# Attention normalizer: a broadcast by DMA becomes a broadcast by matmul

### Which function is being tuned?

```python
q = jnp.concatenate([q_content, q_rope], axis=-1)      # 16 heads, 96 features
k = jnp.concatenate([k_content, k_rope], axis=-1)
scores = jnp.einsum('bhqd,bhkd->bhqk', q, k) * scale
scores = jnp.where(causal[None, None], scores, jnp.float32(-jnp.inf))
attn = jax.nn.softmax(scores, axis=-1)
out = jnp.einsum('bhqk,bhkd->bhqd', attn, v)           # v: 64 features a head
...
return out @ W_o
```

### Which lines change?

The DMA that spread the reciprocals goes. In its place TensorE multiplies a row of ones by the row of reciprocals, in fp32 and in two halves of 512 queries, both into the second bank of P3, and ScalarE copies each half to SBUF. The second matmul waits for the first copy. The spread tile shrinks from two buffers to one.

```diff
-    bcn_sb = ar.alloc("bcn_sb", [64, 2048], F32)
+    bcn_sb = ar.alloc("bcn_sb", [64, 1024], F32)
...
-        src_b = vap(rec_row, base, [(0, 64), (1, 1024)])
-        tbc = p.ydma(lambda e, src_b=src_b, j=j: e.dma_start(
-            out=bcn_sb[0:64, j * 1024:(j + 1) * 1024], in_=src_b),
-            waits=rcs + [bcn_free[j]], chain=f"bcn{j}")
-        be = [tbc]
-        rec_war[j] = tbc
+        bb = bank_of(P3, 512)
+        be = []
+        bms = []
+        for half2 in range(2):
+            bm = p.t(lambda e, half2=half2, base=base: e.matmul(
+                P3[0:64, 512:1024], ones_row[0:1, 0:64],
+                rec_row[0:1, base + half2 * 512: base + (half2 + 1) * 512],
+                start=True, stop=True), waits=[rcs[half2]] + pw_waits([bb]))
+            pw_done([bb], bm)
+            bms.append(bm)
+            bev = p.s(lambda e, half2=half2: e.copy(
+                out=bcn_sb[0:64, half2 * 512:(half2 + 1) * 512],
+                in_=P3[0:64, 512:1024]), waits=[bm, bcn_free[0]])
+            pr_done([bb], bev)
+            be.append(bev)
+        rec_war[j] = bms[-1]
...
-            in1=bcn_sb[0:64, j * 1024:(j + 1) * 1024], op=ALU.mult), waits=be)
-        bcn_free[j] = nt
+            in1=bcn_sb[0:64, 0:1024], op=ALU.mult), waits=be)
+        bcn_free[0] = nt
```

More of the change, by code:

```diff
@@ L930, in mla_emit_pv @@
         return tok
-    bcn_free = [None, None]
+    bcn_free = [None]
     rec_i = [0]
@@ L957, in mla_emit_norm @@
         ot_off = oj * 1024
-        src_b = vap(rec_row, base, [(0, 64), (1, 1024)])
-        tbc = p.ydma(lambda e, src_b=src_b, j=j: e.dma_start(
-            out=bcn_sb[0:64, j * 1024:(j + 1) * 1024], in_=src_b),
-            waits=rcs + [bcn_free[j]], chain=f"bcn{j}")
-        be = [tbc]
-        rec_war[j] = tbc
-        nt = p.v(lambda e, h=h, pa=pa, ot_off=ot_off, j=j: e.tensor_tensor(
+        bb = bank_of(P3, 512)
[14 more added lines that the diff above has]
+        rec_war[j] = bms[-1]
+        nt = p.v(lambda e, h=h, pa=pa, ot_off=ot_off: e.tensor_tensor(
             out=attnT[(h % 2) * 64:(h % 2) * 64 + 64,
```

### Where does the old version spend its time?

One profiled execution on the slowest core, in us unless ns is written; L12 is line 12 of the kernel. 1 busy time (PEld: TensorE's weight loads), 2 busy tenths in 40 slices (PEclk: granted clock), 3 DMA queues, 4 the chain that ended last, 5 costly groups with the idle time before them and its releaser, 6 DMA issues.

```text
span 3905.8 us, 40830 instructions; the slowest of 8 cores (3889.9 to 3905.8 us)
## 1 busy us (share of the span) xinstructions
PE 2661.7 (68%) x12016; PEld 1162.2 (30%) x12016; DVE 1243.6 (32%) x2606; ACT 1383.6 (35%) x2273; POOL 216.7 (6%) x208
## 2 busy tenths in 40 slices
PE   2476665455456777888478887886887839779742
PEld 1131122122122334443133333333444214334311
DVE  5457740000001474443701100175443531001112
ACT  1101326556553256771123033046774113113110
POOL 0000000000000230000000000030000000000030
PEclk9986787777778875557689998995555969889865
DMA  2401234544543300000083183110000045155134
GB/s 67 81 1 44 63 65 36 31 28 36 31 28 52 97 1 1 1 1 11 0 116 49 19 106 57 34 21 1 1 1 12 0 61 84 28 73 73 28 115 143
DMA packets 119899, 165.91 MB, mean 42 GB/s; under 512 B 32090, under 2 KB 84956, under 8 KB 118666
## 3 DMA queue, kind: packets, MB, share of 16 engines
q0 software_dynamic: 86624, 82.83, 15.1%
q1 hardware_dynamic: 33068, 80.47, 12.8%
HBM read 208.35 MB, written 29.36 MB: 61 GB/s over the span
## 4 chain that ended last, share of the span: by engine, by line
PE 49%; DMA 17%; DVE 14%; ACT 10%; issue 8%; POOL 1%; SPq 1%; DVEq 0%; ACTq 0%; POOLq 0%
PE P L1692 8%; PE P L1634 7%; PE P L1626 7%; DMA bcn_sb<-rec_row 5%; PE P L505 4%; PE P L873 4%; PE P L921 4%; ACT pn L1335 3%; DVE misc L1331 3%; DMA w1a<-w 2%; DMA w2b<-w 2%; PE P L1358 2%; DMA x_ld<-x 2%; PE P L1389 2%; PE P L1493 2%
## 5 line engine op out<-in xcount | busy, mean ns | idle before, releaser
L1626 PE MATMUL P<-hln,w1a 128*128 128x512 bf16 (+1 forms) x1408 | 339.4, 385 | 158.0 <-DMA w1a<-w 157.8
L887 ACT ACTIVATE ptb<-P,misc 128x1024 bf16<-128x1024 f32 (+7 forms) x384 | 319.8, 864 | 274.0 <-PE P L873 244.2
L921 PE MATMUL P<-ptb,v 128*65 128x512 bf16 (+3 forms) x640 | 213.1, 402 | 248.5 <-DVE attnT L964 248.3
L1634 PE MATMUL P<-hln,w1g 128*128 128x512 bf16 (+1 forms) x1408 | 334.4, 380 | 10.2 <-DMA w1g<-w 8.7
L1645 ACT ACTIVATE asc<-P,lt_g 128x512 bf16<-128x512 f32 (+1 forms) x176 | 120.9, 687 | 555.2 <-PE P L1626 287.9
L1659 DVE TENSOR_TENSOR mid<-asc,glu 128x512 bf16<-128x512 bf16 (+1 forms) x176 | 74.9, 425 | 657.2 <-ACT glu L1652 657.2
L873 PE MATMUL P<-qh,kh 96*128 96x512 bf16 (+3 forms) x640 | 209.5, 397 | 76.4 <-ACT ptb L887 65.0
L964 DVE TENSOR_TENSOR attnT<-P,bcn_sb 64x1024 bf16<-64x1024 f32 x32 | 38.9, 1217 | 647.6 <-DMA bcn_sb<-rec_row 647.6
L1626 PEld LDWEIGHTS P<-hln,w1a 128*128 128x128 bf16 (+1 forms) x1408 | 138.4, 99 | 331.7 <-issue 171.2
L1692 PE MATMUL P<-mid,w2a 128*128 128x512 bf16 x704 | 172.3, 396 | 88.5 <-DMA w2b<-w 88.5
L1343 ACT ACTIVATE pz<-pn,misc 128x640 bf16<-128x640 bf16 (+4 forms) x256 | 194.9, 761 | 98.5 <-DVE misc L1340 93.0
(11 more groups left out here) (201 smaller groups left out, 3532.4 us busy)
## 6 DMA issues: line engine op xcount, KB each, us to landing
w1a<-w POOLq DMA_DIRECT2D x16, 1024.0 KB, 11.2
w1g<-w POOLq DMA_DIRECT2D x16, 1024.0 KB, 15.9
w2a<-w POOLq DMA_DIRECT2D x4, 2816.0 KB, 21.5
w2b<-w POOLq DMA_DIRECT2D x4, 2560.0 KB, 18.9
xstage<-x SPq DMA_DIRECT2D x16, 512.0 KB, 3.3
bcn_sb<-rec_row SPq DMA_DIRECT2D x32, 256.0 KB, 11.0
s_scratch<-s_stage SPq DMA_DIRECT2D x32, 256.0 KB, 2.4
s_ld<-s_scratch SPq DMA_DIRECT2D x8, 1024.0 KB, 5.9
```

What stands on the lines that cost most here:

```text
L887: ex = p.s(lambda e, pt=pt, off=off, lspan=lspan, pb=pb: e.activation(out=pt_sb[pb][:, 0:lspan], in_=pt[:, off:off + lspan], func=AF.Exp, ...
L921: stop=stop, h=h, ot_off=ot_off: e.matmul(P1[0:65, ot_off + lo: ot_off + lo + n], v65[:, kc * 1040 + h * 65: kc * 1040 + h * 65 + 65], pt_ ...
L1626: sla=sla, hlo=hlo, w1a=w1a: e.matmul(sla[0][0:wdt, sla[1]:sla[1] + 512], w1a[jj][:, k * gw + mi * 128: k * gw + mi * 128 + wdt], hln[:, k ...
L1634: slg=slg, hlo=hlo, w1g=w1g: e.matmul(slg[0][0:wdt, slg[1]:slg[1] + 512], w1g[jj][:, k * gw + mi * 128: k * gw + mi * 128 + wdt], hln[:, k ...
```

### What were the times without the change?

| what | value |
|---|---|
| time, median of 2 runs | 3929.33 us (3905.4 and 3953.25) |
| profiled execution | 3907.32 us, span 3905.8 us |
| attention loop, 564 to 1235 us: span | 671 us |
| TensorE, ScalarE, VectorE busy in it | 336.89, 384.09, 38.24 us |
| spread of the reciprocals, issue to landing | 11.0 us, 32 times |
| granted TensorE clock, 730 to 745 us | 0.57 |
| the same, 745 to 749 us | 0.50 |
| the same, 749 to 757 us | 1.00 |
| both engines busy in 749 to 757 us (8 us) | TensorE 7.91, ScalarE 7.97 us |

### What did the forecast say?

TensorE and ScalarE nearly fill the attention loop, with TensorE standing still once a head. Gains of 77 to 113 us less losses of 60 to 90 us, leaned to 30 us off 3905 us, gave 3878 us, range 3832 to 3925 us.

### Did it help?

The kernel now needs 0.9% less time.

| | before | after |
|---|---|---|
| time, median | 3906.72 us (17 runs) | 3869.44 us (18 runs) |
| ratio to before, 95% interval | | 0.991 (0.9886 to 0.9934) |
| attention loop on core 5 | 549.6 to 1236.3 us, 686.7 us | 540.0 to 1191.8 us, 651.8 us |

The kernel is 0.9% faster, about 35 us. The loop is measured here from TensorE's first score matmul to its first matmul of the output projection. On core 5 it lost 34.9 us, as much as the median time did. The other cores agree: the loop took 685.4 to 688.7 us on all eight before, and 651.8 to 653.6 us on cores 4 to 7 after. Outside the loop the program did not change, and there core 5 lost another 22 us between these two executions. That part took it between 3165 and 3219 us in the profiled executions of all six kernels of this document, so the loop is the better measure.

What follows compares the result with a forecast made beforehand.

Steps and rivals of the forecast that it cites:

- The prediction's sum: Attention loop: gain at 17 waited-for ends less loss at 15 head ends, from 53 us gained to 13 us lost.
- The lean: Attention loop: shorter standstills may spare some of the 0.50 clock after them, so 30 us off 3905 us.
- The waited-for ends: Pass 0 of each head and the loop's last pass: TensorE resumes 4.5 to 6.6 us sooner, 17 times, 77 to 113 us.
- The hidden ends: Fifteen head ends whose DMA was hidden: exponentials come 4 to 6 us later, costing 60 to 90 us.
- The price of the fp32 matmul: Each broadcast matmul on TensorE: two records of 1.06 us each, so one costs 2.1 us.
- the opposite scenario: Both fp32 matmuls at half clock everywhere: exposed chain gains 41 us, hidden ends lose 105 us, kernel about 3970 us.
- The clock behind the standstill: After TensorE's standstills in the loop: shorter standstills may spare some of the 0.50 clock; no separate size given.
- The rival that the kernel gains because 32 transfers of 256 KB are gone: All 32 pass ends: gain spread evenly; near 3885 us with exposed ends alone, 3888 us with hidden alone; no chance given.

### Why was the prediction right, and which term was mis-sized?

The main cause, shown. The matmul broadcast gains where TensorE waits for the normalization and loses where it did not have to, and the first is a little more than the second. With the matmul only at the 17 ends that are waited for (pass 0 of each of 16 heads, and the last pass of the loop) the kernel took 3773.56 us, ratio 0.9692 (0.9604 to 0.978), and its attention loop was 114.4 us shorter than before on core 5. With the matmul only at the 15 head ends whose DMA was hidden it took 3967.1 us, ratio 1.0192 (1.0119 to 1.0264), and the loop was 77.8 us longer. The sum, -36.6 us, is close to the -34.9 us of the whole change.

- **Direction and size: right, the nearness of the size in part by luck.** Forecast were about 3878 us, some 30 us off; measured were 3869.44 us and 35 us off. The prediction's sum ran from 53 us gained to 13 us lost, 20 us in the middle. The lean from there to 30 us rested on a clock that would recover, and it did not (below). Taken off the 3905 us that it names, 30 us give 3875 us and not 3878, a slip of no weight.
- **The waited-for ends: right, at the upper end.** The prediction let TensorE resume 4.5 to 6.6 us sooner at each of 17 ends, 77 to 113 us. ScalarE computes each reciprocal by a logarithm and an exponential. The chain from the first logarithm to TensorE's next product fell from 15.21 to 8.54 us, 6.7 us, and the run with these ends alone gives 114.4 us, 6.7 us an end.
- **The hidden ends: right.** The prediction had the exponentials come 4 to 6 us later at each of 15 head ends, 60 to 90 us. The exponential behind the first came about 4.5 us later, a slower stretch of TensorE followed, and the run with these ends alone gives 77.8 us, 5.2 us an end. The cause is the order of the queues. On TensorE the broadcasts stand ahead of the next head's value products, and on ScalarE the first copy stands behind an exponential. Before, a DMA of 11.0 us did the same work while both engines went on.
- **The price of the fp32 matmul: mis-sized.** The prediction took the 1.06 us of a record as the price at full clock, 2.1 us a matmul, and feared twice that at half clock. The rows after show the two levels. A broadcast takes 1.04 us in its two records where the clock is full, and 1.93 us where it is 0.5; one record takes 0.587 us or 1.056 us. The 32 matmuls of a later stage of before that the 1.06 us was borrowed from took at least 1.056 us each, and the clock there was 0.50 in the stretches looked at (3138 to 3143 us, for one). So these were half-clock rows, and 2.1 us was already the dear case. The lower bound of the gain, the upper bound of the loss, and the 3970 us of the opposite scenario, in which both fp32 matmuls run at half clock, all used a price of 4.2 us that no row of after has. That scenario's condition nearly came: on core 5 the second broadcast ran at half clock at all 32 ends and the first at 15 of them, and the loop still gained 34.9 us. In the Trainium skill, "TensorE: Matmul & The Clock Gate", section "Part 1: The HAM clock gate (the 'warmup' mystery)", the clock gate gives the engine two states, 1.2 and 2.4 GHz; the two durations agree with that. In the Trainium skill, "FP8 and Floating Point Precision", section "TensorE Precision Notes", true fp32 takes four passes through the array. The rows agree where matmuls follow each other at half clock. Two broadcasts in a row, as the kernel with two banks has them, took 3.64 us and one 1.93 us, so the second added 1.71 us; the bf16 products of 512 columns behind the old wait started every 0.43 us (two in 0.85 us, at 746.08 and 746.93 us), and 1.71 us is 4.0 times that. Alone, a broadcast took 1.93 us in fp32 and 0.60 us in bf16, 3.2 times as much.
- **The clock behind the standstill: wrong step, small.** The prediction leaned to the gain because shorter standstills might spare some of the half-speed stretch. They did not. Behind the wait the clock took 4.5 us on average to come back to full before, counted from TensorE's first product, and 5.3 us after. At a head's end it got worse: 0.50 for 5.8 us, against 0.59 for 4 us. TensorE was busy with broadcasts for 3.9 of the 7 us of the shorter wait, and the clock stayed at 0.50.
- **What on the new chain costs time, shown.** With the reciprocals in bf16, and the two matmuls in the same places, the loop was 50.3 us shorter than with the whole change. The chain fell by about 1.4 us an end, which is what one of the two matmuls saves (1.93 less 0.60 us) and not both: the first ends before the exponential that its copy stands behind. With the two halves in two banks, so that the second matmul does not wait for the first copy, the loop was 48.3 us shorter: about 1.0 us at most ends, 2.4 us at five where both matmuls still ran at full clock, and a shorter half-speed stretch behind the waits. Neither was tried together with the DMA at the heads' ends.

The rival that the kernel gains because 32 transfers of 256 KB are gone falls: 15 of them taken away at the hidden ends made it slower. Not tried is the copy on VectorE, which was busy for 39 of the 652 us of the loop.

### What carries over to other kernels?

Replace a slow but parallel DMA by engine work only at the places where the chain of waits passes through it. At the places where the DMA was hidden, the same replacement puts an in-order engine's wait into a queue that had none, and here two thirds of the gain went that way (77.8 of 114.4 us). Before pricing an instruction from rows of another stage, read the granted clock of that stage. Before explaining a run by one end of its timeline, look at the others: of 16 such ends, five can be of another kind.

### What did the runs show of the hardware that was not expected?

- An fp32 matmul of 512 columns with one row of contraction is two records, 1.04 us together at full clock and 1.93 us at half. The same shape in bf16 is one record of 0.37 us and 0.60 us.
- The same place in a standstill does not give the same clock. With the matmul everywhere, the first broadcast of a waited-for end began 1.56 us behind the logarithm and ran at full clock (1.04 us) at 592.48 us and at half (1.94 us) at 713.99 us. Where the first broadcast at the head's end just before had run wholly at half clock, that of the next waited-for end ran at full, at six of six ends of core 5; where the clock had changed within it, the next took 1.79 to 1.94 us, at nine of nine. Why is not shown. The second broadcast of an end ran at half clock at all 32 ends (1.89 to 1.94 us).
- With two banks, four records took 2.13 to 2.25 us at five waited-for ends and 3.64 us at the other 11. So 1 us of waiting taken away saved 2.4 us at the five and 1.0 us at most others.
- A spread of one row of 1024 fp32 values over 64 partitions took 11.0 us from issue to landing in the median (11.9 at most, core 5) in every run that had it, whether 15, 17 or 32 of them were left.
